# Attention units: who splits the expert weights, and where the row sums of the softmax are added

## The chip, the cores and the metric

The kernel runs on one core of one Trainium2 chip. The metric is the device time of one launch in microseconds (us); three runs of the kernel before took 877.24, 873.55 and 874.37 us, median 874.37. The engines are named PE (TensorE), ACT (ScalarE), DVE (VectorE), POOL (GpSimd) and SP (SyncE, which only issues DMAs).

## The reference, cut to what matters

```
x = x + gnn(layernorm(x), adj)                # 2048 tokens of 256 features
x = x + ffn(layernorm(x)[None], ...)[0]
ffn: q, k, v = x Wq + bq, x Wk + bk, x Wv + bv        # 8 heads of 32
     attn = softmax(q k^T / sqrt(32));  o = (attn v) Wo + bo
     h = layernorm(x + o);  e = argmax softmax(h gate_W + gate_b)
     out = gate * (gelu(h W1[e] + b1[e]) W2[e] + b2[e])   # 8 experts, 256 -> 1024 -> 256
```

The change lies in the stage that computes the attention. That stage also prepares the expert weights W1 and W2 for later: each is scaled by 64 and split into a float16 high part and a float16 low part, whose sum stands for the float32 number.

## The kernel before, in words

Four stages follow one another: the projections, the attention, the routing, the experts. Every engine has its own list of instructions in a fixed order, written out in the code; semaphores are the only link between engines.

The attention is cut into 32 units: 8 heads by 4 groups of 512 queries. A unit walks over 16 key tiles, j = 0 to 15. At each j PE issues a score product (L678, called E_j below) into one of two PSUM tiles, and ACT takes the exponent of it into `p_ring` (L724). E_j waits until the exponent of j-2 is done, since the two PSUM tiles alternate. Behind E_j PE issues a "maximum" product (L617, called M_j below): one of 16 that compute the raw scores of the unit two ahead. DVE reduces them in pairs (`reduce_pair`, L741, called R_0 to R_7 below; R_i needs M of j = 2i+1). The two `ps_m` buffers alternate as well, so that M_4 waits for R_0, M_6 for R_1 and so on.

Around these lie, in a unit u:

- `values` (L635), the product of four exponent tiles with the values, after j = 1 (of the unit before), 5, 9 and 13;
- `add_pairs` (L594) on POOL, which adds exponent tiles two by two, four times in a unit. Additions 0 and 2 wait until PE has consumed the pair sums before them (L592);
- `sums` (L648), which sums those pairs over the keys on PE: the first half of unit u after j = 13, the second after j = 5 of unit u+1. The first half waits for `o_normed` and `row_ready` (L644 and L645), since it overwrites the PSUM tile `ps_d` that `normalise` and `make_row` read;
- `turn_maxima` and `over_column_tiles` (L626, L657) after j = 8, then `make_row` (L758, L760) behind R_3 and `normalise` (L765, L769) behind R_4 on DVE; `join_maxima` (L748) behind R_7;
- on ACT `copy_values` (L705) after exponent 2, `copy_sums` (L710) after 6, `weights_hi` (L715) after 7;
- on SP the loads and stores of each unit: the row of maxima (L547), which E_0 of the next unit waits for, the output (L553), and the load of the next weight piece (L541), which waits until the low part of the piece before is made.

The weight piece of a unit, 128 x 1024 float32 in `stage`, is scaled by POOL in place (L586), its high part is made by ACT (L715), its low part by POOL (L602), between additions 1 and 2.

Of the kernel before, what the change touches and what calls it, by code (L numbers as in the profile page):

```python
# [460 lines left out]
def phase_attend(nc, T, dr):  # L461
# [8 lines left out]
    with ExitStack() as ctx:  # L470
# [6 lines left out]
        def sem(name):  # L477
            return ctx.enter_context(nc.semaphore(name))
# [26 lines left out]
        ones_ready, add_ready = sem("ones_ready"), sem("add_ready")  # L505
        o_copied, d_copied, added_up = sem("o_copied"), sem("d_copied"), sem("added_up")
        inv_ready, o_normed, o_stored = sem("inv_ready"), sem("o_normed"), T["o_stored"]
        w_loaded, w_scaled, w_hi, w_split = sem("w_loaded"), sem("w_scaled"), sem("w_hi"), sem("w_split")
        block = ctx.enter_context(nc.Block())

        w1 = dr["W1"].rearrange("e (c p) f -> c p e f", p=P)
# [2 lines left out]
        def halves(u):  # L514

            e, c = u // 4, u % 4
            if c < KC:
                return [T[w][:, e, c, :] for w in ("w1h", "w1l")]
            return [T[w][:, e, (c - KC) * 4:(c - KC + 1) * 4, :].rearrange("p f d -> p (f d)") for w in ("w2h", "w2l")]
# [57 lines left out]
        @block.gpsimd  # L577
        def _(pool):
            nc.gpsimd.memset(k_st[QW:QM, :, :], -MS).then_inc(k_const, 1)
            pool.wait_ge(k_const, 1)  # L580
            nc.gpsimd.memset(ones[:, :], 1.0).then_inc(ones_ready, 1)
            pool.wait_ge(ones_ready, 1)

            def scale_weights(u):
                pool.wait_ge(w_loaded, 16 * (u + 1))
                nc.gpsimd.tensor_scalar(stage[:, :], stage[:, :], WS, 1.0, ALU.mult, ALU.mult).then_inc(w_scaled, 1)  # L586

            def add_pairs(u, g):
                n = GROUPS * u + g
                pool.wait_ge(probs_ready, KG * (n + 1))  # L590
                if g % 2 == 0 and n:
                    pool.wait_ge(sums_done, n // 2)  # L592
                tiles = p_ring[:, n % RING, :, :]
                nc.gpsimd.tensor_tensor(pair_sum[:, g % 2, :, :], tiles[:, 0:2, :], tiles[:, 2:4, :], ALU.add).then_inc(pairs_added, 1)  # L594

            scale_weights(0)
            for u in range(UNITS):
                add_pairs(u, 0)
                add_pairs(u, 1)
                hi, lo = halves(u)  # L600
                pool.wait_ge(w_hi, u + 1)
                nc.gpsimd.tensor_tensor(lo, stage[:, :], hi, ALU.subtract).then_inc(w_split, 1)  # L602
                add_pairs(u, 2)
                add_pairs(u, 3)
                if u + 1 < UNITS:
                    scale_weights(u + 1)

        @block.tensor
        def _(pe):
            def piece_of_maxima(u, j):  # L610
                head, c, n = u // NG, u % NG, PAIRS * u + j // 2
                if j == 0:
                    pe.wait_ge(q_in[c], 48 * (head + 1))
                    pe.wait_ge(k_in, 48 * (head + 1))
                if j % 2 == 0 and n >= 2:
                    pe.wait_ge(pair_max, n - 1)
                m = nc.tensor.matmul(ps_m[j // 2 % 2][:, j % 2, :], q_st[0:QW, c, (j // NG) * P:(j // NG + 1) * P],  # L617
                                     k_st[0:QW, head % 2, (j % NG) * GW:(j % NG + 1) * GW], start=True, stop=True)
                if j % 2:
                    m.then_inc(pair_done, 1)  # L620

            def turn_maxima(u):
                pe.wait_ge(max_ready, u + 1)
                if u >= 2:
                    pe.wait_ge(d_copied, u - 1)
                nc.tensor.transpose(ps_r, max_col[:, :], ident[:, :]).then_inc(max_turned, 1)  # L626

            def values(u, g):

                n = GROUPS * u + g  # L630
                pe.wait_ge(probs_ready, KG * (n + 1))
                if g == 0 and u:
                    pe.wait_ge(o_copied, u)
                for i in range(KG):
                    m = nc.tensor.matmul(ps_o[i * HD:(i + 1) * HD, :], v_all[:, KG * g + i, u // NG, :],  # L635
                                         p_ring[:, n % RING, i, :],
                                         start=g == 0, stop=g == GROUPS - 1, skip_group_check=True)
                m.then_inc(values_done, 1)

            def sums(u, half):  # L640

                if half == 0:
                    if u:
                        pe.wait_ge(o_normed, u)  # L644
                    pe.wait_ge(row_ready, min(u + 2, UNITS))  # L645
                pe.wait_ge(pairs_added, GROUPS * u + 2 * half + 2)
                for i in range(KG):
                    m = nc.tensor.matmul(ps_d[i * HD:(i + 1) * HD, :], ones[:, :], pair_sum[:, i // 2, i % 2, :],  # L648
                                         start=half == 0, stop=half == 1, skip_group_check=True)
                m.then_inc(sums_done, 1)  # L650

            def over_column_tiles(u):

                pe.wait_ge(o_copied, u + 1)
                pe.wait_ge(d_copied, u + 1)
                for g in range(GT):
                    m = nc.tensor.matmul(ps_s[g * HD:(g + 1) * HD, :], add_up[:, :],  # L657
                                         od_raw[:, g, :, :].rearrange("p a q -> p (a q)"),
                                         start=True, stop=True, skip_group_check=True)
                m.then_inc(added_up, 1)  # L660

            for j in range(NT):
                piece_of_maxima(0, j)
            turn_maxima(0)
            for j in range(NT):
                piece_of_maxima(1, j)
            pe.wait_ge(k_const, 1)
            pe.wait_ge(ones_ready, 1)
            pe.wait_ge(add_ready, 1)
            for u in range(UNITS):  # L670
                head, c = u // NG, u % NG
                for j in range(NT):
                    n = NT * u + j
                    if j == 0:
                        pe.wait_ge(row_in[c], 32 * (head + 1))
                    if n >= 2:
                        pe.wait_ge(probs_ready, n - 1)
                    nc.tensor.matmul(ps_e[j % 2][:, :], k_st[0:QM, head % 2, j * P:(j + 1) * P], q_st[0:QM, c, :],  # L678
                                     start=True, stop=True).then_inc(scores_done, 1)
                    if u + 2 < UNITS:  # L680
                        piece_of_maxima(u + 2, j)
                    if j == 1 and u:
                        values(u - 1, GROUPS - 1)
                    if j in (5, 9, 13):
                        values(u, j // KG - 1)
                    if j == 5 and u:
                        sums(u - 1, 1)
                    if j == 13:
                        sums(u, 0)
                    if j == 8:  # L690
                        if u + 1 < UNITS:
                            turn_maxima(u + 1)
                        if u:
                            over_column_tiles(u - 1)
            values(UNITS - 1, GROUPS - 1)
            sums(UNITS - 1, 1)
            over_column_tiles(UNITS - 1)

        @block.scalar
        def _(act):  # L700
# [10 lines left out]
                                     ACT.Copy).then_inc(d_copied, 1)  # L711

            def weights_hi(u):
                act.wait_ge(w_scaled, u + 1)
                nc.scalar.activation(halves(u)[0], stage[:, :], ACT.Copy).then_inc(w_hi, 1)  # L715

            for u in range(UNITS):
                for j in range(NT):
# [6 lines left out]
                                         scale=SCALE / MS).then_inc(probs_ready, 1)  # L725
                    if j == 2 and u:
                        copy_values(u - 1)
                    if j == 6 and u:
                        copy_sums(u - 1)
                    if j == 7:  # L730
                        weights_hi(u)
            copy_values(UNITS - 1)
            copy_sums(UNITS - 1)
# [2 lines left out]
        def _(dve):  # L736
# [26 lines left out]
            def normalise(u):  # L763
# [3 lines left out]
                if u:  # L767
                    dve.wait_ge(o_stored, 16 * GT * u)
                nc.vector.tensor_tensor(o_unit[:, :], ps_s[:, 0:P], inv[:, :], ALU.mult).then_inc(o_normed, 1)  # L769

            nc.vector.tensor_reduce(add_up[:, :], ident[:, :].rearrange("p (g d) -> p d g", d=HD), AX.X,
                                    ALU.add).then_inc(add_ready, 1)
            for u in range(2):
# [5 lines left out]
            for u in range(UNITS):  # L779
                for i in range(PAIRS):  # L780
                    if u + 2 < UNITS:
                        reduce_pair(u + 2, i)
                    if i == 3 and u + 1 < UNITS:
                        make_row(u + 1)
                    if i == 4 and u:
                        normalise(u - 1)
                if u + 2 < UNITS:
                    join_maxima(u + 2)
            normalise(UNITS - 1)


# [603 lines left out]
```

## Time and profile before

| | us |
|---|---|
| median of three runs | 874.37 |
| the profiled execution, its own time | 876.14 |
| its span, first to last instruction | 874.4 |
| PE busy | 748.3 (86%) |
| DVE busy | 569.0 (65%) |
| POOL busy | 558.0 (64%) |
| ACT busy | 465.6 (53%) |
| one attention unit, start to start (E_0 at 301.36, the one before 15.50 earlier) | 15.50 |

The shares are means over four stages with different limits; the attention takes the stretch from about 128 to 650 us. In it the same pattern of instructions returns every 15.50 us, so one unit read in order of time tells what a change there is worth. PE's busy time contains waits inside its pipeline and is not a measure of how full it is; the starts of its instructions are.

### The profile page before, as it was taken

Reading aid. Unit: us, or ns where it says so; the run is one execution under the profiler, and the core shown is the slowest. Engines: PE = TensorE matmul, PEld = TensorE weight load, DVE = VectorE, ACT = ScalarE, POOL = GpSimd, SP = SyncE. Lnnn points to the kernel's source line nnn. Section 1 sums busy time; section 2 is a strip of 40 time slices with the busy share of each in tenths; the row PEclk is TensorE's granted clock in tenths of the full one; section 3 lists DMA queues with packets and bytes.
Section 4 is the critical chain, followed back from the end, with each engine's and each line's share of the span. In section 5 each row is a group of like instructions: output and inputs, shape, how many; then the busy total and the mean of one; then the engine's idle time right before and its main releaser. Section 6 shows DMA issues by size and latency. Waiting matters only on the chain. (4 is left out here: it accounts for less than half of the span.)

```text
span 874.4 us, 14553 instructions
## 1 busy us (share of the span) xinstructions
PE 748.3 (86%) x5083; PEld 339.4 (39%) x5083; DVE 569.0 (65%) x919; ACT 465.6 (53%) x939; POOL 558.0 (64%) x380
## 2 busy tenths in 40 slices
PE   3586958999999999999999999999757846999996
PEld 1465731222222222222222222222115635999885
DVE  5987619777767777777776777777115663565553
ACT  1565621766667666667666667666720104444441
POOL 2699951787878878788887878878844301333331
PEclk9799975999999999999999999999977758999998
DMA  9885342121211212112121111211116216676660
GB/s 336 312 259 187 117 137 55 49 63 32 70 46 34 80 33 64 51 35 79 32 65 51 38 59 50 64 33 38 45 46 185 90 31 247 245 256 241 233 247 15
DMA packets 64695, 95.07 MB, mean 109 GB/s; under 512 B 11884, under 2 KB 51760, under 8 KB 62448
## 3 DMA queue, kind: packets, MB, share of 16 engines
q1 hardware_dynamic: 61680, 86.00, 30.0%
q0 software_dynamic: 2944, 8.14, 3.2%
q8 instruction: 42, 0.69, 0.3%
q14 instruction: 29, 0.24, 0.1%
HBM read 55.24 MB, written 15.61 MB: 81 GB/s over the span
## 5 line engine op out<-in xcount | busy, mean ns | idle before, releaser
L724 ACT ACTIVATE p_ring<-ps_e 128x512 f32<-128x512 f32 x512 | 285.3, 600 | 187.1 <-PE ps_e L678 184.9
L741 DVE TENSOR_REDUCE max_part<-ps_m 128x1 f32<-128x1024 f32 x256 | 309.0, 1220 | 116.2 <-PE ps_m L617 115.0
L594 POOL TENSOR_TENSOR pair_sum<-p_ring 128x1024 f32<-128x1024 f32 x128 | 298.7, 2353 | 113.2 <-PE ps_d L648 94.4
L678 PE MATMUL ps_e<-q_st,k_st 98*128 98x512 f16 x512 | 197.8, 389 | 22.1 <-ACT p_ring L724 15.1
L617 PE MATMUL ps_m<-k_st,q_st 96*128 96x512 f16 x512 | 200.3, 399 | 11.3 <-DMA q_st<-qh_scratch 8.9
L678 PEld LDWEIGHTS ps_e<-q_st,k_st 98*128 98x128 f16 x512 | 49.0, 97 | 251.5 <-ACT p_ring L724 165.3
L635 PE MATMUL ps_o<-p_ring,v_all 128*32 128x512 f32 x1024 | 136.4, 605 | 1.0 <-ACT p_ring L724 1.0
L1269 ACT ACTIVATE hid<-ps_h,b_b 128x128 f32<-128x128 f32 x184 | 52.7, 370 | 71.6 <-DVE b_b L1287 49.8
L1182 POOL DMA_INDIRECT out<-out_b,to_row x23 | 25.4, 1105 | 94.7 <-DVE out_b L1311 93.1
L648 PE MATMUL ps_d<-pair_sum,ones_b 128*32 128x512 f32 x512 | 67.5, 599 | 2.3 <-POOL pair_sum L594 2.3
L617 PEld LDWEIGHTS ps_m<-k_st,q_st 96*128 96x128 f16 x512 | 49.9, 100 | 41.4 <-DVE max_part L741 13.7
L1207 PE MATMUL ps_h<-th,w1h_b 128*128 128x128 f16 x368 | 51.1, 221 | 6.1 <-DVE tl L1281 3.8
L1207 PE MATMUL ps_h<-th,w1l_b 128*128 128x128 f16 x368 | 51.2, 221 | 0.0
L1207 PE MATMUL ps_h<-tl,w1h_b 128*128 128x128 f16 x368 | 51.1, 221 | 0.0
L1213 PE MATMUL ps_y<-w2h,hid_l 128*128 x184 | 50.2, 273 | 0.0
L1213 PE MATMUL ps_y<-w2h,hid_h 128*128 x184 | 50.2, 273 | 0.0
L1213 PE MATMUL ps_y<-w2l,hid_h 128*128 x184 | 50.2, 273 | 0.0
L765 DVE RECIPROCAL inv<-ps_d 128x128 f32<-128x128 f32 x32 | 30.0, 936 | 25.0 <-PE ps_d L657 25.0
L635 PEld LDWEIGHTS ps_o<-p_ring,v_all 128*32 128x32 f32 x1024 | 20.1, 108 | 54.4 <-ACT p_ring L724 28.3
L1176 POOL DMA_INDIRECT tok<-hx_scratch,from_row x23 | 22.6, 981 | 28.0 <-POOLq L811 21.3
L285 DVE CUSTOM_DVE_ANT_0 junk_v<-adj_b,xn 128x2048 f32<-128x2048 int32 x16 | 37.6, 2352 | 3.9 <-ACT xn L404 3.4
L1296 DVE TENSOR_SCALAR hid_h<-hid 128x512 f16<-128x512 f32 x46 | 19.5, 424 | 31.0 <-ACT hid L1269 29.8
(190 smaller groups left out, 1020.7 us busy)
## 6 DMA issues: line engine op xcount, KB each, us to landing
adj_b<-in_adj SPq DMA_DIRECT2D x16, 1024.0 KB, 8.1
stage<-in_W SPq DMA_DIRECT2D x32, 512.0 KB, 3.8
w1h_b<-w1h SPq DMA_DIRECT2D x23, 512.0 KB
w1l_b<-w1l SPq DMA_DIRECT2D x23, 512.0 KB
k_st<-kh_scratch SPq DMA_DIRECT2D x24, 128.0 KB, 2.6
q_st<-qh_scratch SPq DMA_DIRECT2D x96, 32.0 KB, 2.4
x_all<-in_x SPq DMA_DIRECT2D x4, 512.0 KB, 5.5
kh_scratch<-qk SPq DMA_DIRECT2D x32, 64.0 KB, 2.0
```

Source lines behind the costliest of these rows:

```text
L285: nc.vector.tensor_tensor_reduce(out=junk_v[:, :], in0=adj_b[:, t % RING, :], in1=xn0[:, :], scale=1.0, scalar=0.0, op0=ALU.mult, op1=ALU.add,
L594: nc.gpsimd.tensor_tensor(pair_sum[:, g % 2, :, :], tiles[:, 0:2, :], tiles[:, 2:4, :], ALU.add).then_inc(pairs_added, 1)
L617: m = nc.tensor.matmul(ps_m[j // 2 % 2][:, j % 2, :], q_st[0:QW, c, (j // NG) * P:(j // NG + 1) * P], k_st[0:QW, head % 2, (j % NG) * GW:( ...
L635: m = nc.tensor.matmul(ps_o[i * HD:(i + 1) * HD, :], v_all[:, KG * g + i, u // NG, :], p_ring[:, n % RING, i, :], start=g == 0, stop=g == ...
L648: m = nc.tensor.matmul(ps_d[i * HD:(i + 1) * HD, :], ones[:, :], pair_sum[:, i // 2, i % 2, :], start=half == 0, stop=half == 1, skip_grou ...
L678: nc.tensor.matmul(ps_e[j % 2][:, :], k_st[0:QM, head % 2, j * P:(j + 1) * P], q_st[0:QM, c, :], start=True, stop=True).then_inc(scores_do ...
L724: nc.scalar.activation(p_ring[:, n % RING, j % KG, :], ps_e[j % 2][:, :], ACT.Exp, scale=SCALE / MS).then_inc(probs_ready, 1)
L741: nc.vector.tensor_reduce(max_part[:, i:i + 1], ps_m[i % 2][:, :, :].rearrange("p a k -> p (a k)"), AX.X, ALU.max).then_inc(pair_max, 1)
L765: nc.vector.reciprocal(inv[:, :], ps_s[:, P:2 * P]).then_inc(inv_ready, 1)
L1207: return nc.tensor.matmul(ps_h[f // HALF][:, (f % HALF) * P:(f % HALF + 1) * P], w1_b[w][:, s % 2, kc, f * P:(f + 1) * P], x[:, s % 2, kc ...
L1213: return nc.tensor.matmul(ps_y[s % 2][:, 0:D], hid16[x][:, s % KEPT, f * P:(f + 1) * P], T[w][:, bass.ds(e, 1), f, :].rearrange("p a d -> ...
L1269: last = nc.scalar.activation(hid[:, f, :], ps_h[half][:, (f % HALF) * P:(f % HALF + 1) * P], ACT.Gelu_apprx_tanh, bias=b1_b[:, s % 2, f:f ...
```

## The change

POOL no longer scales or splits weights and only adds pairs. ACT makes the high part straight from the loaded weights, with the scale in its instruction, and does so after exponent 12. DVE makes the low part in one instruction, (stage * 64) - high, at the end of its unit, behind `join_maxima`. The two halves of `sums` are issued after j = 15 and j = 7 (of the next unit), where no `values` stands. The transposition and the sum over column tiles follow j = 11, `copy_sums` exponent 8, `make_row` R_5, and `normalise` R_6.

```
-            def scale_weights(u):
-                pool.wait_ge(w_loaded, 16 * (u + 1))
-                nc.gpsimd.tensor_scalar(stage[:, :], stage[:, :], WS, 1.0, ALU.mult, ALU.mult).then_inc(w_scaled, 1)
...
-            scale_weights(0)
             for u in range(UNITS):
-                add_pairs(u, 0)
-                add_pairs(u, 1)
-                hi, lo = halves(u)
-                pool.wait_ge(w_hi, u + 1)
-                nc.gpsimd.tensor_tensor(lo, stage[:, :], hi, ALU.subtract).then_inc(w_split, 1)
-                add_pairs(u, 2)
-                add_pairs(u, 3)
-                if u + 1 < UNITS:
-                    scale_weights(u + 1)
+                for g in range(GROUPS):
+                    add_pairs(u, g)
...
-                    if j == 5 and u:
+                    if j == 7 and u:
                         sums(u - 1, 1)
-                    if j == 13:
+                    if j == 15:
                         sums(u, 0)
-                    if j == 8:
+                    if j == 11:
                         if u + 1 < UNITS:
                             turn_maxima(u + 1)
                         if u:
                             over_column_tiles(u - 1)
...
             def weights_hi(u):
-                act.wait_ge(w_scaled, u + 1)
-                nc.scalar.activation(halves(u)[0], stage[:, :], ACT.Copy).then_inc(w_hi, 1)
+                act.wait_ge(w_loaded, 16 * (u + 1))
+                nc.scalar.activation(halves(u)[0], stage[:, :], ACT.Copy, scale=WS).then_inc(w_hi, 1)
...
-                    if j == 6 and u:
+                    if j == 8 and u:
                         copy_sums(u - 1)
-                    if j == 7:
+                    if j == 12:
                         weights_hi(u)
...
+            def weights_lo(u):
+                hi, lo = halves(u)
+                dve.wait_ge(w_hi, u + 1)
+                nc.vector.scalar_tensor_tensor(lo, stage[:, :], WS, hi, ALU.mult, ALU.subtract).then_inc(w_split, 1)
...
-                    if i == 3 and u + 1 < UNITS:
+                    if i == 5 and u + 1 < UNITS:
                         make_row(u + 1)
-                    if i == 4 and u:
+                    if i == 6 and u:
                         normalise(u - 1)
                 if u + 2 < UNITS:
                     join_maxima(u + 2)
+                weights_lo(u)
             normalise(UNITS - 1)
```

## Rows read from the trace of the kernel before

**Rows 1.** Busy time by stretch: from:to, length, PE, PEld, DVE, ACT, POOL, clock, DMA, GB/s.
```profile
301.30:316.80 15.50, 14.90 (x89) 3.64 (x89) 11.39 (x14) 10.48 (x20) 12.44 (x7) 1.00 0.17 45
611.40:626.00 14.60, 11.74 (x73) 2.69 (x73) 3.09 (x6) 10.48 (x20) 12.43 (x7) 1.00 0.13 41
```
**Rows 2.** Order of time, PE and POOL: start, duration, instruction, idle before it.
```profile
291.30 1.04 PE L648 MATMUL ps_d<-pair_sum,ones_b 128*32 128x512 f32 x8
...
292.27 0.39 PE L678 MATMUL ps_e<-q_st,k_st 98*128 98x512 f16 x1
...
292.52 4.67 POOL L594 TENSOR_TENSOR pair_sum<-p_ring 128x1024 f32<-128x1024 f32 x2 [1.91 <-PE ps_d L648]
...
293.57 0.38 PE L617 MATMUL ps_m<-k_st,q_st 96*128 96x512 f16 x1
...
294.14 1.07 ACT L715 ACTIVATE w1h<-stage 128x1024 f16<-128x1024 f32 x1
...
294.70 0.39 PE L678 MATMUL ps_e<-q_st,k_st 98*128 98x512 f16 x1
...
294.92 0.38 PE L617 MATMUL ps_m<-k_st,q_st 96*128 96x512 f16 x1
...
296.23 0.39 PE L678 MATMUL ps_e<-q_st,k_st 98*128 98x512 f16 x1
```
**Rows 3.** Order of time, PE, the first third of the next unit.
```profile
301.36 0.38 PE L678 MATMUL ps_e<-q_st,k_st 98*128 98x512 f16 x1
...
304.62 0.38 PE L617 MATMUL ps_m<-k_st,q_st 96*128 96x512 f16 x1
...
305.38 0.39 PE L678 MATMUL ps_e<-q_st,k_st 98*128 98x512 f16 x1 [0.37 <-ACT p_ring L724]
```
**Rows 4.** Order of time, DVE, with the last maximum product of the unit.
```profile
296.54 0.94 DVE L765 RECIPROCAL inv<-ps_d 128x128 f32<-128x128 f32 x1
...
297.51 0.29 DVE L769 TENSOR_TENSOR o_unit_t<-ps_d,inv 128x128 f32<-128x128 f32 x1
...
297.72 2.35 DVE L741 TENSOR_REDUCE max_part<-ps_m 128x1 f32<-128x1024 f32 x2
...
300.86 0.38 PE L617 MATMUL ps_m<-k_st,q_st 96*128 96x512 f16 x1
...
301.28 1.23 DVE L741 TENSOR_REDUCE max_part<-ps_m 128x1 f32<-128x1024 f32 x1 [1.21 <-PE ps_m L617]
...
302.54 0.16 DVE L748 TENSOR_REDUCE max_col<-max_part 128x4 f32<-128x8 f32 x1
```
**Rows 5.** Groups by line and shape, DVE: busy us, mean ns, idle before.
```profile
L1298 DVE SCALAR_TENSOR_TENSOR hid_l<-hid,hid_h 128x512 f16<-128x512 f32 x46 | 31.8, 692 | 1.6
```
**Rows 6.** One line's instructions, L298: duration ns min/median/max, first and last start.
```profile
L298 DVE SCALAR_TENSOR_TENSOR x_all<-z_b,x_all x16: 424/469/804, 27.7 to 104.4; 128x256 f32<-128x256 f32 x16
```
**Rows 7.** Order of time, projection stage, DVE and POOL where they start close together.
```profile
60.26 2.28 DVE L285 CUSTOM_DVE_ANT_0 junk_v<-adj_b,xn 128x2048 f32<-128x2048 int32 x1
60.28 2.51 POOL L213 CAST qk<-qk 128x256 f16<-128x256 f32 x1
...
65.12 0.40 POOL L213 CAST qk<-qk 128x256 f16<-128x256 f32 x1
65.20 0.59 DVE L298 SCALAR_TENSOR_TENSOR x_all<-z_b,x_all 128x256 f32<-128x256 f32 x1
...
80.21 0.67 POOL L215 TENSOR_TENSOR qk<-qk 128x256 f16<-128x256 f32 x1
80.35 0.80 DVE L298 SCALAR_TENSOR_TENSOR x_all<-z_b,x_all 128x256 f32<-128x256 f32 x1
80.86 0.72 POOL L197 TENSOR_SCALAR xn_b<-x_all,rstd,nmr 128x256 f32<-128x256 f32 x1
```
**Rows 8.** Order of time, SP's queue: the row of maxima.
```profile
295.51 1.21 SPq L547 DMA_DIRECT2D q_st<-max_row  x2
```
**Rows 9.** DMA issues: KB each, median us from issue to landing.
```profile
q_st<-qh_scratch SPq DMA_DIRECT2D x96, 32.0 KB, 2.4
```

More of the change, by code:

```diff
@@ L507, in phase_attend @@
         inv_ready, o_normed, o_stored = sem("inv_ready"), sem("o_normed"), T["o_stored"]
-        w_loaded, w_scaled, w_hi, w_split = sem("w_loaded"), sem("w_scaled"), sem("w_hi"), sem("w_split")
+        w_loaded, w_hi, w_split = sem("w_loaded"), sem("w_hi"), sem("w_split")
         block = ctx.enter_context(nc.Block())
```

## The prediction

> **What bounds the kernel now.** I read the page's busy shares first, then the table by stretch, then one unit in order of time. The page says no more than that all four engines work through the attention. The table shows a unit of 15.50 us in which PE is busy 14.90, POOL 12.44, DVE 11.39 and ACT 10.48, at a granted clock of 1.00 [rows 1]. Order of time shows that PE's chain of issues sets the length. A score or a maximum product takes 0.22 us from start to start (294.70 to 294.92) [rows 2], a `values` block between M and the next score 1.31 (294.92 to 296.23), turning plus summing over column tiles 1.13 (293.57 to 294.70). PE stops where a score waits for an exponent, most of all at E_5, after `copy_values` has taken ACT's time: E_0 to E_5 takes 4.02 us [rows 3]. POOL is not the bound: before its two additions it sits idle 1.91 us, waiting for PE [rows 2]. So relieving POOL is worth nothing by itself; what counts is what the new order does to PE and to what PE waits for.
>
> **The new unit, step by step**, with E_0 at 0. Each step below is one that the change leaves or moves.
>
> *PE.* Up to E_5 nothing is changed (`copy_values` stays behind exponent 2): 4.02. M_5 4.24, `values`, E_6 5.55, then E_6 to M_7 is three steps of 0.22 (0.67 with rounding): 6.22. Now the moved second half of `sums`. It stood behind `values` with no gap; alone it must pay the change-over on both sides. From its start to the next score it takes 0.97 (291.30 to 292.27) [rows 2], behind an M at most as much as a `values` block, 1.31. So E_8 is at 7.53, M_9 8.20, E_10 9.51, M_11 10.18, turn and sum over tiles, E_12 11.31, M_13 11.98, `values`, E_14 13.29, M_15 13.96. `weights_hi` (1.07 us [rows 2]) now lies behind exponent 12, under the `values` block after j = 13; it may hold E_15 back by 0.07, since exponent 13 then ends about 0.4 after E_14; the next step covers this.
>
> *The first half of `sums`* could start at 13.96 + 0.34 = 14.30 (1.31 less 0.97). But it waits for `normalise`, which now stands behind R_6, and R_6 needs M_13. DVE starts a reduction 0.42 after the M (300.86 to 301.28) [rows 4]: R_6 at 12.40 (R_5 and the two halves of `make_row` are through by then: 10.60 + 1.13 + 0.5 = 12.2). The reciprocal follows a reduction after 1.13 (two of them take 2.35, one 1.22), the product after another 0.97 (296.54 to 297.51) [rows 4]: it starts at 14.50 and ends at 14.79. A release takes 0.05, so `sums` starts at 14.84 instead of 14.30 and the next E_0 is at 15.81. The wait costs 0.54, or 0.47 beyond the delay of E_15. That alone makes a unit 0.31 longer than 15.50: two lone change-overs and this wait eat more than the vanished PE stalls at E_8, E_12 and E_0 give.
>
> *The row of maxima* must land before E_0. `make_row` ends at about 12.3, the two issues take 1.21 [rows 8], so the last is under way at 12.9. Landing is not shown for this transfer; the nearest is the q load, 2.4 [rows 9]: 15.3. Bounds 14.5 to 16.5; only the upper end would add, up to 0.7 a unit. I take nothing: covered to 15.81.
>
> *DVE's new instruction.* R_7 starts 0.21 after the product (297.51 to 297.72): 14.71; `join_maxima` 1.26 later (301.28 to 302.54): 15.97; `weights_lo` 0.19 behind it (0.16 and a gap of 0.03): **16.16**. Its length: an operation of its kind on 512 columns takes 0.692 us [rows 5], on 256 at least 0.424 [rows 6], so 0.268 per 256 columns: 1.23 for 1024; bounds 1.1 (fewer fixed costs) to 1.38 (twice the 512). Unhindered it ends at 17.39, R_0 runs from 17.30 to 18.52, and M_4, which waits for it, is due at 15.81 + 3.26 = 19.07 [rows 3]: hidden, with 0.5 to spare. The Trainium skill, "VectorE: DVE Perf Modes", section on the TRN2 errata, gives 58 cycles and one per column for an operation from SBUF to SBUF; an estimate by that is 1.13 us here and a sum lower by some 3 us in all.
>
> *But it does not run unhindered.* `weights_lo` has two inputs in SBUF, which no DVE instruction of this stage had before. In the projection stage there are such ones, beside POOL's work [rows 7]. At 60.26 DVE starts one and POOL at 60.28 a cast: the cast takes 2.51 where others take 0.40. At 65.12 POOL starts first and DVE at 65.20: now the cast takes 0.40 and DVE 0.59 instead of 0.42. At 80.21 POOL adds two tensors for 0.67, and DVE, starting at 80.35, takes 0.80 instead of 0.42. So whichever starts first keeps the other out, nearly to its own end: 80.35 + 0.80 - 0.42 = 80.73 is 0.15 before POOL's end. The Trainium skill, "SBUF — State Buffer", section "Who interferes with whom", puts it as an exclusive lock on a read port that VectorE's second input shares with GpSimd, given by issue order. By that rule the order of the two starts in this unit decides 30 us, and it speaks against the change.
>
> POOL's addition 2 starts 1.22 after the first half of `sums` starts (291.30 to 292.52): 14.84 + 1.22 = **16.06**, 0.10 before `weights_lo`. It runs 2.34 (4.67 for two) [rows 2]. `weights_lo` gets the port at 16.06 + 2.34 - 0.15 = 18.25 and ends at 19.48; R_0 runs from 19.39 to 20.61, and M_4 comes at 20.66 instead of 19.07. E_5 follows M_4 by 0.22: 20.88 instead of 15.81 + 4.02 = 19.83, 1.05 later (part of the 1.59 lies under the wait that E_5 has anyway). Everything behind E_5 shifts by that, and keeps its distances, so it repeats each unit. POOL's own addition 3 is held up by 1.2 us; the ring slot that it frees is wanted only at exponent 8, and the sums at j = 7, both over 1 us later.
>
> **Sum.** A unit: 15.81 + 1.05 = 16.86, that is 1.36 more than 15.50. Units 1 to 29 have `normalise`, maxima and a `weights_lo` ahead: 29 x 1.36 = 39.4. Unit 0 has no second half of `sums` and no `normalise`: about -0.1. Unit 30 has no maxima and took 14.60 [rows 1]; with steps of 0.22 per score it goes E_5 3.60, E_6 4.92, `sums`, E_8 6.45, E_10 7.98, E_11 8.49 (exponent 9), E_12 9.62, E_14 11.16, E_15 12.14 (exponent 13 behind `weights_hi`), `sums`, 13.4: -1.2. In unit 31 addition 2 starts at the same distance from E_0 as before, so the tail is unchanged. The weight loads now start 1.6 us into the next unit and are wanted 10 us later; POOL's two dropped operations gave PE nothing. The clock I leave at 1.00: unit 30 had it with PE busy 11.74 of 14.60. Total +38.1: the profiled execution, 876.14, becomes 914.3; the median of the runs, 1.8 lower, becomes **912.5 us**, 4.4% slower.
>
> **Rivals.**
> *VectorE first.* The margin is 0.10 us out of a chain of six intervals. If `weights_lo` gets the port first, addition 2 waits 1.2 and is still done before exponent 4 of the next unit wants its slot. Then a unit is 15.81: 29 x 0.31 - 1.3 = +7.7, 882 us. For it: at 60.26 a lead of 0.02 was enough. Against: POOL's lead of 0.08 at 65.12 was enough too, and in unit 0, with no wait for `normalise`, POOL leads by over 0.3.
> *Faster.* DVE's chain from M_13 to the product is shorter than I read by 0.5 or more, so that `sums` starts at once, and the port costs nothing. The unit is then 13.96 + 0.07 + 1.31 = 15.34, and the time 29 x -0.16 - 1.3 = -5.9, 868.5 us. It decides from the product ending before 14.3. The stops at E_8, E_12 and E_0 do vanish; the rows of DVE speak against it, each of these intervals repeating in every unit.
> *Both additions first.* Had `weights_lo` to let addition 3 pass as well, M_4 would come 2.3 later: 29 x 2.3 = 67 more, 980 us. Against: at 80.35 DVE was served ahead of POOL's operation of 80.86.
> *No change to be told:* the wait is partly shorter and the port free, 870 to 878 us.
> *Alternating:* the lead changes from unit to unit, about 897.
>
> **From these to the numbers.** Chances: forecast 0.55, VectorE first 0.22, faster 0.08, no change 0.07, both additions 0.05, alternating 0.03. The forecast's own range is 903 to 922 (0.15 a unit either way for length of `weights_lo`, release and landing times, and half as much again upward). The range with VectorE first is 878 to 922, which leaves out less than 2 in 10. This kernel's measurement tells no change from about 0.5% (870 to 878.7). Faster than that 0.08; within it 0.09, with the lower edge of VectorE first; slower 0.83.
>
> **What would show it.** After: units at a distance of 16.9 us (15.8 if VectorE is first, 15.3 if faster); in the DVE rows of `weights_lo` a mean near 3.3 us instead of 1.2, and M_4 (L617) waiting for `max_part` about 1.6 us in each unit; the first half of `sums` (L648 in the old count) waiting for the product; POOL's additions lengthened for every second one, or the first of each pair in the rival. I am wrong if `weights_lo` takes 1.2 us, if PE has no wait on DVE, or if the row's landing ends the wait at E_0.

## The result, and the profile after

The changed kernel takes 880.69 us (median of four runs, 880.3 to 880.81) against 873.96 us before: a ratio of 1.0069, 95% interval [1.0047, 1.0092]. Measured again beside the experiments it is 1.0091 [1.007, 1.0113]. It is slower, but by 7 us and not by the 38 us of the forecast. It lies inside the range (878 to 922), near its lower end, and is that of the first rival (882 us).

The page of the changed kernel: busy time by engine, and the groups that the change touches (busy us, mean ns of one, then the idle time before them and what ended it):

```profile
PE 744.8 (85%) x5083; PEld 332.9 (38%) x5083; DVE 605.2 (69%) x951; ACT 469.1 (53%) x939; POOL 489.5 (56%) x316
...
L590 POOL TENSOR_TENSOR pair_sum<-p_ring 128x1024 f32<-128x1024 f32 x128 | 329.4, 2594 | 194.3 <-PE ps_d L636 168.4
...
L636 PE MATMUL ps_d<-pair_sum,ones_b 128*32 128x512 f32 x512 | 68.9, 610 | 17.0 <-DVE o_unit_t L757 12.5
```

POOL is down from 558.0 to 489.5 us and PE gains nothing by it. Two marks are new. An addition takes 2594 ns in the mean where it took 2353, though nothing in it was changed; and `sums` (now L636) waits for `o_unit`, the product of `normalise`.

One unit of the changed kernel, busy time by stretch (columns as in [rows 1]):

```profile
304.48:320.20 15.72, 14.88 (x94) 3.51 (x90) 12.46 (x15) 10.60 (x19) 10.37 (x4) 1.00 0.18 45
```

The same unit's beginning in order of time, from the product of `normalise` (now L757) to the next R_0:

```profile
303.13 0.29 DVE L757 TENSOR_TENSOR o_unit_t<-ps_d,inv 128x128 f32<-128x128 f32 x1
303.34 1.21 DVE L729 TENSOR_REDUCE max_part<-ps_m 128x1 f32<-128x1024 f32 x1
...
303.48 1.06 PE L636 MATMUL ps_d<-pair_sum,ones_b 128*32 128x512 f32 x8 [0.43 <-DVE o_unit_t L757]
304.48 0.39 PE L666 MATMUL ps_e<-q_st,k_st 98*128 98x512 f16 x1
304.59 0.16 DVE L736 TENSOR_REDUCE max_col<-max_part 128x4 f32<-128x8 f32 x1
304.67 1.22 DVE L762 SCALAR_TENSOR_TENSOR w1l<-stage,w1h 128x1024 f16<-128x1024 f32 x1
...
304.72 5.69 POOL L590 TENSOR_TENSOR pair_sum<-p_ring 128x1024 f32<-128x1024 f32 x2 [3.50 <-PE ps_d L636]
...
305.80 1.22 DVE L729 TENSOR_REDUCE max_part<-ps_m 128x1 f32<-128x1024 f32 x1
```

The unit is 15.72 us long against 15.50 [rows 1]. VectorE's low part starts at 304.67 and POOL's addition at 304.72: DVE is first by 0.05 us, takes its 1.22 us, and POOL's two additions take 5.69 instead of 4.67 [rows 2]. It is so in 28 of the 32 units; in one more the lead is 0.35, and in the last two POOL's addition is 2 us away. POOL has room for that; PE never sees it. `sums` starts 0.35 after the product starts, so the wait for `normalise` is real.

For the low part of unit 0, made at the start of the next unit, the order is the other way round, and there the forecast can be watched:

```profile
162.23 5.64 POOL L590 TENSOR_TENSOR pair_sum<-p_ring 128x1024 f32<-128x1024 f32 x2 [4.54 <-PE ps_d L636]
...
162.42 3.24 DVE L762 SCALAR_TENSOR_TENSOR w1l<-stage,w1h 128x1024 f16<-128x1024 f32 x1
...
166.85 0.39 PE L605 MATMUL ps_m<-k_st,q_st 96*128 96x512 f16 x1 [1.44 <-DVE max_part L729]
...
167.08 0.38 PE L666 MATMUL ps_e<-q_st,k_st 98*128 98x512 f16 x1
```

POOL leads by 0.19, the low part takes 3.24 us, M_4 waits 1.44, and E_5 comes 5.10 us after the E_0 of its unit (161.98) instead of 4.02 [rows 3]: 1.08 later. It happens once in 32 units.

Where the time went: in the changed kernel 28 distances between one `normalise` and the next are 15.71 or 15.72 us, which against 15.50 is 6.1 us. The last `normalise` starts at 654.54 instead of 648.14, 6.4 later. What follows the attention, whose code is unchanged, took 224.1 us in this trace and 226.3 in that of before, and between 221 and 228 in the traces of the experiments; that scatter is large enough to set two kernels with the same attention 3 us apart.

### The profile page after: what moved, and what is told of

It is laid out like the page before. It is cut to its first block and busy times, and to the rows that moved or that the text cites. A ratio compares the mean times of both kernels' runs of the same rounds, so it can differ in the third digit from the quotient of the medians.

```text
span 878.6 us, 14521 instructions
## 1 busy us (share of the span) xinstructions
PE 744.8 (85%) x5083; PEld 332.9 (38%) x5083; DVE 605.2 (69%) x951; ACT 469.1 (53%) x939; POOL 489.5 (56%) x316
## 5 line engine op out<-in xcount | busy, mean ns | idle before, releaser
L590 POOL TENSOR_TENSOR pair_sum<-p_ring 128x1024 f32<-128x1024 f32 x128 | 329.4, 2594 | 194.3 <-PE ps_d L636 168.4
L712 ACT ACTIVATE p_ring<-ps_e 128x512 f32<-128x512 f32 x512 | 288.2, 598 | 188.0 <-PE ps_e L666 187.8
L636 PE MATMUL ps_d<-pair_sum,ones_b 128*32 128x512 f32 x512 | 68.9, 610 | 17.0 <-DVE o_unit_t L757 12.5
```

Of the source, the lines that this page charges most:

```text
L712: nc.scalar.activation(p_ring[:, n % RING, j % KG, :], ps_e[j % 2][:, :], ACT.Exp, scale=SCALE / MS).then_inc(probs_ready, 1)
```

## The experiments

**Who is first decides (e1).** The first experiment puts one small VectorE copy ahead of the low part.

```
                 if u + 2 < UNITS:
                     join_maxima(u + 2)
+                nc.vector.tensor_copy(spare[:, :], add_up[:, :])
                 weights_lo(u)
```

> The changed kernel with one small VectorE copy (128 x 32, float32) ahead of the low part; its output is used by nobody. Port theory: in the changed kernel the low part starts 0.05 us before GpSimd's addition 2 in units 1 and on. The copy puts it behind by 0.05 to 0.15 us, so it is held out for all of that addition: the low part takes 3.2 to 3.3 us instead of 1.22, M_4 waits 1.4 to 1.6 us on a reduction, a unit goes from 15.72 to 16.8 us, and the time from 880.7 to some 911 us (905 to 916). Rival, no exclusion but only extra work on VectorE: 0.1 us a unit, hidden, 880 to 884 us.

Measured: 921.23 us, ratio 1.0501 [1.0473, 1.0529]. In order of time, from two units:

```profile
299.98 0.17 DVE L783 COPY spare_b<-add_up 128x32 f32<-128x32 f32 x1
...
300.03 5.65 POOL L591 TENSOR_TENSOR pair_sum<-p_ring 128x1024 f32<-128x1024 f32 x2 [3.49 <-PE ps_d L637]
300.06 3.42 DVE L763 SCALAR_TENSOR_TENSOR w1l<-stage,w1h 128x1024 f16<-128x1024 f32 x1
...
304.67 0.39 PE L606 MATMUL ps_m<-k_st,q_st 96*128 96x512 f16 x1 [1.44 <-DVE max_part L730]
...
321.46 0.46 PE L606 MATMUL ps_m<-k_st,q_st 96*128 96x512 f16 x1 [1.44 <-DVE max_part L730]
321.71 0.63 PE L667 MATMUL ps_e<-q_st,k_st 98*128 98x512 f16 x1
...
322.70 1.94 PE L624 MATMUL ps_o<-p_ring,v_all 128*32 128x512 f32 x8
```

Busy time of the two units by stretch:

```profile
299.79:316.58 16.79, 14.88 (x94) 3.58 (x90) 14.56 (x16) 10.60 (x19) 10.32 (x4) 1.00 0.23 66
316.58:334.94 18.36, 16.45 (x93) 3.74 (x90) 14.64 (x16) 10.60 (x19) 10.31 (x4) 0.91 0.13 39
```

A copy of 0.17 us, whose result nobody uses, costs some 40 us. It puts the low part 0.03 us behind POOL's addition instead of 0.05 ahead; the low part takes 3.42 instead of 1.22, M_4 waits 1.44 us, and the unit is 16.79 us long: the port theory to the letter (16.8), and the forecast's unit (16.86). The measured time is still above the 905 to 916 that I expected, and the second unit shows why: after M_4's wait the granted clock falls for some 3 us (E_5 takes 0.63 us instead of 0.39, `values` 1.94 instead of 1.07), so that this unit takes 18.36, 1.57 more than the others. Seven units in the trace have such a stretch. The copy does not itself slow the addition beside it (2.36 us each time, as before); what it moves is the order. The forecast had left the clock at full speed.

**The removed wait that costs (e4).** `normalise` goes behind R_5, so that `sums` need not wait for it.

```
-                    if i == 6 and u:
+                    if i == 5 and u:
                         normalise(u - 1)
```

> The changed kernel with normalise behind R_5 (right after make_row) instead of behind R_6. The first half of sums then has no wait for it and starts 0.5 us earlier. If only that wait counted, the unit would be 15.2 us and the time 866 us. My theory: the wait also kept GpSimd's addition 2 behind the low part; without it the addition starts 1.56 us after M_15 and the low part 1.75 after, so the low part is held out: 3.2 us long, M_4 1.6 us late, E_5 1.05 us late, unit 16.3 us, time 895 to 900 us, slower although a wait was taken away.

Measured: 916.23 us, ratio 1.0464 [1.0445, 1.0482]. In order of time:

```profile
313.03 0.29 DVE L757 TENSOR_TENSOR o_unit_t<-ps_d,inv 128x128 f32<-128x128 f32 x1
...
314.03 1.06 PE L636 MATMUL ps_d<-pair_sum,ones_b 128*32 128x512 f32 x8
...
315.27 5.64 POOL L590 TENSOR_TENSOR pair_sum<-p_ring 128x1024 f32<-128x1024 f32 x2 [3.00 <-PE ps_d L636]
...
315.69 3.02 DVE L762 SCALAR_TENSOR_TENSOR w1l<-stage,w1h 128x1024 f16<-128x1024 f32 x1
```

Two units by stretch:

```profile
315.03:331.31 16.28, 14.81 (x94) 3.59 (x90) 14.05 (x15) 10.61 (x19) 10.32 (x4) 1.00 0.17 43
331.31:349.16 17.85, 16.38 (x93) 3.75 (x89) 14.03 (x15) 10.71 (x19) 10.32 (x4) 0.90 0.13 40
```

The product is through 0.7 us before `sums` starts, so the wait is gone; and the kernel is some 35 us slower than the changed one (916.23 against 880.69). PE was waiting for `normalise`, and by that wait POOL's addition came behind the low part. The unit is 16.28 as expected; again the granted clock falls, here in 14 units, nearly every second (17.85), which is what the expectation of 895 to 900 us missed.

**One input or two (e8, e9).** Is it the second input in SBUF that is kept out, or any VectorE instruction that reads SBUF? Both kernels have the small copy ahead. Both leave out the subtraction: ScalarE writes the weights times 64 into the low part after exponent 13, so the expert weights are wrong, while the rest does all its work. They differ in one VectorE instruction.

```
-                nc.vector.scalar_tensor_tensor(lo, stage[:, :], WS, hi, ALU.mult, ALU.subtract).then_inc(w_split, 1)
+                nc.vector.tensor_reduce(spare_max[:, :], stage[:, :], AX.X, ALU.max).then_inc(w_split, 1)                                  # e8
+                nc.vector.scalar_tensor_tensor(spare_lo[:, :], stage[:, :], WS, hi, ALU.mult, ALU.subtract).then_inc(w_split, 1)  # e9
```

> e1 (small copy ahead, so that GpSimd's addition 2 is first) with the two-input instruction replaced by a reduction over the same 1024 columns of stage: one input in SBUF. ScalarE writes stage times 64 into the low part behind exponent 13, so the expert weights are wrong by that; the rest of the kernel does all its work. Theory that the second SBUF input is what is kept out: the reduction takes 1.2 us though GpSimd is first, unit 15.72 us (up to 15.9 for ScalarE's extra instruction), 880 to 885 us. Rival, any VectorE instruction that reads SBUF is kept out: 3.2 us or more, 912 to 922 us.

> The control to e8: all the same, ScalarE's extra instruction too, but VectorE's instruction is the two-input one of the changed kernel, written into a scratch tile. Low part again without its subtraction. Second-input theory: 3.4 us, M_4 waits, units 16.8 us and some of them 18.4 with a lower clock, 915 to 925 us. If ScalarE's extra instruction had been what moves e8, both would have the same time.

Measured: one input 880.40 us, ratio 1.0076 [1.0041, 1.0112]; two inputs 910.33 us, ratio 1.0416 [1.0376, 1.0456]. Order of time in the kernel with one input:

```profile
306.34 4.67 POOL L593 TENSOR_TENSOR pair_sum<-p_ring 128x1024 f32<-128x1024 f32 x2 [3.51 <-PE ps_d L639]
306.36 1.21 DVE L768 TENSOR_REDUCE spare_max<-stage 128x1 f32<-128x1024 f32 x1
```

The instructions of L768 in the kernel with two inputs (duration ns min/median/max), and behind them one moment of it in order of time:

```profile
L768 DVE SCALAR_TENSOR_TENSOR spare_lo<-stage,w1h x16: 1211/3409/3416, 166.1 to 649.3; 128x1024 f16<-128x1024 f32 x16
L768 DVE SCALAR_TENSOR_TENSOR spare_lo<-stage,w2h x16: 1218/2316/3417, 197.5 to 676.2; 128x1024 f16<-128x1024 f32 x16
```

```profile
313.29 5.77 POOL L593 TENSOR_TENSOR pair_sum<-p_ring 128x1024 f32<-128x1024 f32 x2 [3.51 <-PE ps_d L639]
313.32 1.22 DVE L768 SCALAR_TENSOR_TENSOR spare_lo<-stage,w1h 128x1024 f16<-128x1024 f32 x1
```

POOL is first in both. The reduction, with one input, is neither held up nor does it hold up POOL (4.67). With two inputs one side always waits. The kernel with two inputs has units of 15.72, 16.78 and 18.36 us mixed: at a reported lead of 0.03 us for POOL, DVE got in first at 313.32 and POOL's pair took 5.77. Hence its time is short of the 915 expected. To the nanosecond the trace shows an order in this: of its 28 units with such a lead, DVE was served first in all 8 with a lead of 26 ns and in 2 of 9 with 27, POOL in the other 7 and in all 11 with 28 to 31. In e1, with leads of 27 to 29, it was always POOL. So behind this copy the order turns at a reported lead of POOL's of about 0.027 us; no run shows where it turns without the copy.

But the number of inputs is not all. The small copy has one input as well, and in unit 0, where it starts 0.20 after POOL, it is kept out (2.20 us instead of 0.17; in e1 and e9 too). First e8, then two instructions of the kernel before:

```profile
163.74 4.67 POOL L593 TENSOR_TENSOR pair_sum<-p_ring 128x1024 f32<-128x1024 f32 x2 [4.59 <-PE ps_d L639]
163.94 2.20 DVE L788 COPY spare_b<-add_up 128x32 f32<-128x32 f32 x1
```

```profile
64.62 0.55 POOL L197 TENSOR_SCALAR xn_b<-x_all,rstd,nmr 128x256 f32<-128x256 f32 x1
64.69 0.48 DVE L295 SCALAR_TENSOR_TENSOR z_b<-wn_bc,sg_col,ps_g 128x256 f32<-128x256 f32 x1
```

The reduction of e8 differs from the low part in its output too: one column instead of 1024. L295 speaks against the output as the cause: an operation of the same kind as the low part that writes 256 columns to SBUF, with one wide input from SBUF and one from PSUM, takes 0.48 us in all its 16 places, also 0.07 us behind POOL. So an operation of this kind is kept out by its second wide input from SBUF, a reduction from SBUF is not kept out, and a copy from SBUF to SBUF is.

**Which part of the change costs (e2, e3, and the changed kernel again).**

```
# e2: the changed kernel with sums at 13 and 5, turning at 8, copy_sums at 6, make_row at 3, normalise at 4
# e3: the kernel before with sums at 15 and 7, turning at 11, copy_sums at 8, weights_hi at 12, make_row at 5, normalise at 6
```

> Only the weights part of the change: high part on ScalarE from the raw weights after exponent 12, low part on VectorE at the end of its unit; sums, turning, copy_sums, make_row and normalise stand where they stood before. My theory: the loss comes from the spreading. Here sums are back at j = 13, GpSimd's addition 2 is nearly over when the low part comes (302.64 against 302.62 in the clock of the unit read before), M_4 is late by 0.4 us, which lies under the wait that E_5 has anyway: unit 15.50 us, time 874 us, ratio to before 0.998 to 1.003. Rival, the loss comes from the new work on VectorE: 880 to 882 us here.

> Only the spreading: sums after j = 15 and 7, turning after 11, copy_sums after exponent 8, weights_hi after exponent 12, make_row behind R_5, normalise behind R_6; GpSimd still scales the weights and makes the low part. My theory: unit 15.72 us as in the changed kernel, since its loss is two lone change-overs (0.44) and the wait of sums for normalise (0.5) against the vanished stops (0.7): 880 to 881 us. Rival, the weights part is what costs: 874 us.

> The changed kernel itself, beside the others on one chip. Its attention and that of e3 (spreading only) have the same unit, 15.72 us, and end 6.4 and 6.7 us later than before's; so its ratio to before should be that of e3 as well, 1.002 to 1.007, and what differs between the two traces lies behind the attention.

Measured: weights alone 875.46 us, ratio 1.0 [0.9983, 1.0018]; spreading alone 877.53 us, 1.0024 [1.0009, 1.0039]; the changed kernel again 882.23 us, 1.0091 [1.007, 1.0113]. The first two ran on one chip and the last on another, each beside the kernel before. In order of time, first spreading alone, then the weights alone:

```profile
304.18 0.29 DVE L769 TENSOR_TENSOR o_unit_t<-ps_d,inv 128x128 f32<-128x128 f32 x1
...
304.52 1.06 PE L648 MATMUL ps_d<-pair_sum,ones_b 128*32 128x512 f32 x8 [0.43 <-DVE o_unit_t L769]
```

```profile
303.58 1.26 DVE L762 SCALAR_TENSOR_TENSOR w1l<-stage,w1h 128x1024 f16<-128x1024 f32 x1
...
306.03 0.39 PE L605 MATMUL ps_m<-k_st,q_st 96*128 96x512 f16 x1 [0.28 <-DVE max_part L729]
```

With the weights alone the unit is 15.50: M_4 waits 0.28 us and that lies under the wait of E_5. With the spreading alone it is 15.72, and the last `normalise` starts at 654.86 (the changed kernel: 654.54, and 654.17 when it was run again). So the longer unit comes from the spreading. The expectation of 880 to 881 us for it was missed by 3 us, and that of equal ratios was missed too. In the traces that difference lies behind the attention: from the last `normalise` to the end of the span 220.9 us in e3, 224.1 and 224.8 in the two of the changed kernel, and 224.5 in e2, which ran on e3's chip. Why the routing stage was shorter in e3, with the same code, stays open.

**The low part apart (e5).** This is e4, normalise early, with one more move. The low part moves to a place where POOL does not add.

```
+                    if i == 2 and u:
+                        weights_lo(u - 1)
                     if i == 5 and u + 1 < UNITS:
                         make_row(u + 1)
-                    if i == 6 and u:
+                    if i == 5 and u:
                         normalise(u - 1)
...
-                weights_lo(u)
+            weights_lo(UNITS - 1)
             normalise(UNITS - 1)
```

> The kernel of e4 (normalise behind R_5, so no wait of sums for it) with the low part moved as well: VectorE makes the low part of unit u-1 behind R_2 of unit u, some 5.9 us after E_0, when GpSimd has ended addition 3 (4.9) and not begun addition 0 (7.7). Port theory: low part 1.22 us, never held out, M_4 waits for nothing, and the gain of the removed wait now shows: unit 15.2 us, time 29 x 0.5 = 14.5 below the changed kernel, 865 to 868 us. Rival, e4 lost by something else about the early normalise (ps_d, the longer DVE chain): then e5 stays above 880 us.

Measured: 864.97 us, ratio 0.9892 [0.987, 0.9914]. The unit is 15.21 us; the low part starts at 305.07, POOL's next addition at 307.04:

```profile
305.07 1.22 DVE L762 SCALAR_TENSOR_TENSOR w1l<-stage,w1h 128x1024 f16<-128x1024 f32 x1
...
307.04 4.67 POOL L590 TENSOR_TENSOR pair_sum<-p_ring 128x1024 f32<-128x1024 f32 x2 [2.87 <-PE ps_d L636]
```

It has the early `normalise` of e4, so nothing else about that edit was to blame for the 41 us that e4 lost against the kernel before. With neither the wait for `normalise` nor the port in the way the whole change brings 0.3 us a unit. The weights alone brought nothing, so this is most likely the spreading's gain; the spreading with `normalise` early and the weights left on POOL was not run.

**The stop that both kernels kept (e6 on top of e5, e7 on the kernel before).**

```
-                    if j == 2 and u:
+                    if j == 3 and u:
                         copy_values(u - 1)
```

> e5 with copy_values behind exponent 3 instead of 2. The stop at E_5 (0.54 us in every unit of both kernels) comes from copy_values taking ScalarE's time ahead of exponent 3. Behind exponent 3 it still ends before the values block of that unit wants ps_o (4.02 against 4.08 us after E_0). Unit 14.7 us, time 850 to 854 us. Rival: the copy just moves the stop to the values block or to E_6: 862 to 868 us.

> The kernel before with that one edit, copy_values behind exponent 3. If the stop at E_5 is all there is to it: unit 15.0 us, time 858 to 861 us. Rival: PE's double block after j = 5 needs ps_o at once and waits for the copy, 872 to 876 us.

Measured: on top of e5 853.25 us, ratio 0.9749 [0.9721, 0.9777]; in the kernel before, alone, 860.18 us, 0.9835 [0.981, 0.9861]. By stretch and in order of time, on top of e5:

```profile
310.03:324.79 14.76, 14.72 (x93) 3.53 (x89) 12.33 (x15) 10.50 (x19) 9.35 (x4) 1.00 0.15 48
```

```profile
313.08 0.39 PE L666 MATMUL ps_e<-q_st,k_st 98*128 98x512 f16 x1
...
313.40 0.60 ACT L693 ACTIVATE od_raw<-ps_o 128x512 f32<-128x512 f32 x1
...
313.57 0.39 PE L666 MATMUL ps_e<-q_st,k_st 98*128 98x512 f16 x1
```

In the kernel before E_4 starts at 304.40 and E_5 at 305.38 [rows 3], behind the copy of the values:

```profile
304.24 0.59 ACT L705 ACTIVATE od_raw<-ps_o 128x512 f32<-128x512 f32 x1
...
304.40 0.39 PE L678 MATMUL ps_e<-q_st,k_st 98*128 98x512 f16 x1
```

E_4 to E_5 takes 0.49 us instead of 0.98, and E_0 (310.03) to E_5 3.54 instead of 4.02 [rows 3]. One edit gives the kernel before 14 us; with e5 below it, the version is 2.5% faster than before.

## Why the prediction was wrong, point by point

- **PE's chain of issues sets the unit's length, and relieving POOL is worth nothing:** right. The weights alone measured a ratio of 1.0.
- **The two lone change-overs and the wait for `normalise`:** right. Without the port the unit was forecast at 15.81 and is 15.72. The turning block, M_11 to E_12, takes 1.00 instead of 1.13, which is more than the difference. At its old place the transposition, which waits for `copy_sums` in the code, started at 293.93, 0.36 after M_8 and 0.15 after `copy_sums` ended; at the new one `copy_sums` is long done and it starts 0.22 after M_11. The forecast took 1.13 from a row in which that wait was contained [rows 2].
- **Length of the low part unhindered:** 1.23 forecast, 1.22 measured. The 1.13 us worked out from the Trainium skill, "VectorE: DVE Perf Modes", section on the TRN2 errata, is 0.09 too short here.
- **One of two keeps the other out, by order of start:** right, with the price. The low part of unit 0 shows 3.24 us, M_4 4.87 after E_0 instead of 3.26, that is 1.61 later, and E_5 1.08 later (forecast 3.3, 1.59 and 1.05), e1 a unit of 16.79 (forecast 16.86). The Trainium skill, "SBUF — State Buffer", "Who interferes with whom", says that a VectorE instruction with at most one SBUF input does not contend outside the two-port modes, and counts copies among those that can enter such a mode. The reduction of e8 and the low part of e9 agree, 1.21 against 3.41 us. The copy held out for 2.20 us fits such a mode, but no run shows in which mode it ran.
- **Who starts first: this step failed.** The forecast had POOL first by 0.10 us (16.06 against 16.16); DVE is first in 31 of 32 units, in 28 of them by 0.05. Of these 0.15, 0.11 lie in one term: the forecast put `weights_lo` 0.19 behind `join_maxima` (0.16 and a gap of 0.03), and it starts 0.08 behind it (304.59 to 304.67), before `join_maxima` ends. The gap of 0.03 belongs to an instruction that waits for the one before it. In the kernel before R_0 waits for `join_maxima` (`max_ready` in `reduce_pair`) and starts 0.19 behind it (302.54 to 302.73); `weights_lo` waits only for `w_hi`, given long before. The forecast's own rows show the case without such a wait: R_5 starts at 297.72, 0.08 before the product ends at 297.80 [rows 4]. With that, `weights_lo` comes at 16.05 against 16.06 for POOL: no lead for either. The other 0.04 are three smaller terms: `sums` starts 0.35 after the product instead of 0.34, POOL's addition 1.24 after `sums` instead of 1.22, and `join_maxima` 1.46 after the product instead of 1.47. A term of 0.1 us decided 30 us, and I gave POOL first 0.55 and the side on which it fell 0.22, where the rows, read rightly, were near even.
- **The landing of the row ends no wait:** right for the changed kernel; E_0 follows `sums` by 1.00.
- **The clock at 1.00:** right for the changed kernel (1.00 in its units), wrong for the forecast's own case. With the low part held out the clock falls in seven units (e1) or nearly every second one (e4). That is why e1, the forecast's case made real, takes 921 us and not 912.5: seven times 1.57 is 11, and a unit without such a fall is 0.07 shorter than forecast, some 2 in all.
- **Faster if the wait were gone:** that rival's price of 868.5 us is near what e5 measured (865), but only after the low part was moved as well.

## What to carry to other kernels

Where two engines share something that the first to come takes whole, read from the trace not only what each instruction costs but the distance of their starts; if that distance is under what the rows are good for, the time has two values and the forecast should give both near even chances, and the kernel should be changed so that they do not meet. Before a gap between two instructions is taken from a row, look in the code whether the second waits for the first. A wait that looks like pure loss may be what keeps such an order: before it is removed, ask what starts earlier then. And the stop at E_5, about 0.5 us behind a copy on another engine, was worth more than both parts of the change.

## What the runs showed of the hardware that I had not expected

- After a wait of 1.44 us of M_4 the granted clock fell in some of the units from its upper level (2.4 GHz) to the lower (1.2 GHz) for about 3 us, which made a unit 1.57 us longer: in e1 in seven units (in one of them the wait was 1.52, behind the copy kept out), in e4, whose other units are shorter (16.28 against 16.79 us), in 14. The one such wait of the changed kernel (M_4 at 166.85) was followed by no fall. What decides between these is not shown.
- Behind the small copy POOL's addition has to lead by about 0.027 us in reported starts to be first at the port: at 26 ns DVE was served first in all 8 units of e9, at 28 ns and more in none of e1 and e9. An instruction that is kept out shows the wait as its own duration, 3.42 us for 1.22, and not as idle time before it.
- A copy of 32 columns from SBUF to SBUF is kept out as well (2.20 us instead of 0.17 in e8), a reduction of 1024 columns from SBUF is not (1.21).
- Two DVE instructions with no wait between them overlap in the rows: the second starts 0.07 to 0.09 us before the first ends, whether it reads SBUF (`weights_lo`, 304.67, behind `join_maxima`, 304.59 and 0.16 long) or PSUM (R_5, 297.72, behind the product, 297.51 and 0.29 long). One that waits for the first starts 0.03 us after its end (R_0 at 302.73 before, behind `join_maxima`, 302.54 and 0.16 long).
